# Work of the first steps of three stages moved ahead of the stage bounds: key weights, value step, block norm

### What is the reference?

```python
def xattn(hidden_states, ctx):            # (64, 32, 512), (64, 257, 256); H = 16 heads, D = 128
    q = (hidden_states @ Wq).reshape(B, Sq, H, D)
    k = (ctx @ Wk).reshape(B, Skv, H, D)
    v = (ctx @ Wv).reshape(B, Skv, H, D)
    q, k = rmsnorm(q, gq), rmsnorm(k, gk)
    scores = jnp.einsum('bqhd,bkhd->bhqk', q, k) * scale
    out = jnp.einsum('bhqk,bkhd->bqhd', jax.nn.softmax(scores, axis=-1), v)
    return out.reshape(B, Sq, H * D) @ Wo

x = x + xattn(_layernorm(x), ctx)
x = x + attn(_layernorm(x))               # 16 heads of 32: x @ Wqkv.T, softmax, @ Wproj.T + bproj
x = x + ffn(_layernorm(x))                # 8 experts, the best 2 for each row
```

### What was edited?

In `queries`, the key weights are loaded once its first block has its own weights split, and are split one piece a step in its last block; then the first context tile and the last context rows are loaded (the rows twice over instead of a padding with zeros) and the rows are split. The wait for the stores of `queries` moves into `attend`, ahead of its first load of queries. In `attend`, the norm factors of the last rows are turned amid the first keys, the order of the small work on VectorE and GpSimd is another, and in the first sample the next sample's first keys come before the turn of the factors. The first two groups of Wo are loaded in the middle of `attend`, and the wait for its stores moves into the DMA queue of `project_values`. There the first step is split by heads. The norm of the first self-attention block, and the load of the first piece of its weights, move into the last block of `project_values`. The last rows of the projection weights are loaded after all pieces are split.

The core of the diff, in the order of the file:

```diff
-        piece = [mem.sbuf(f"piece{i}", [P, H * D]) for i in range(2)]
+        piece = [mem.sbuf("piece0", [P, H * D]), early]
...
+                    if first:
+                        sp.wait_ge(w_lo, PIECES)
+                        for n in range(KN):
+                            sp.dma_start(keys_raw[n], wk_rows[n]).then_inc(keys_in, 16)
+                    if last:
+                        sp.wait_ge(keys_lo, KN)
+                        sp.dma_start(early[:, 0:ctx_t.shape[2] * ctx_t.shape[3]],
+                                     ctx_t[0].rearrange("p c s -> p (c s)")).then_inc(ctx_t_ahead, 16)
+                        for j in range(P // B):
+                            sp.dma_start(last_raw[:, :, j * B:(j + 1) * B],
+                                         last_t.rearrange("(c p) b -> p c b", p=P)).then_inc(last_in, 16)
                 each_block(sp, block_of)
                 store(BLOCKS - 1, HG - 2)
                 store(BLOCKS - 1, HG - 1)
-                for s in stored:
-                    sp.wait_ge(s, 16 * CC * BLOCKS * HG // 2)
...
+                def keys_high(n):
+                    act.wait_ge(keys_in, 16 * KN)
+                    act.activation(keys_half(n, 0), keys_raw[n], ACT.Copy).then_inc(keys_hi, 1)
...
+                        if last:
+                            keys_high(n)
...
+                def keys_low(n):
+                    dve.wait_ge(keys_hi, n + 1)
+                    dve.tensor_tensor(keys_half(n, 1), keys_raw[n], keys_half(n, 0).bitcast(F32),
+                                      ALU.subtract).then_inc(keys_lo, 1)
...
+                        if last:
+                            keys_low(n)
...
+                dve.wait_ge(last_in, 16 * P // B)
+                dve.tensor_copy(last_hl[0][:, :, :], last_raw).then_inc(last_hi, 1)
+                dve.wait_ge(last_hi, 1)
+                dve.tensor_tensor(last_hl[1][:, :, :], last_raw, last_hl[0][:, :, :].bitcast(F32),
+                                  ALU.subtract).then_inc(last_lo, 1)
                 turn_and_read_out(None, (BLOCKS - 1, HG - 1, False))
...
+    QUERIES_STORED = 16 * CC * (B // 8) * HG // 2
+    LAST_AT = 6
+    TURN_AT = 4
...
-                sp.dma_start(piece[0][:, :, :], wk_rows[0]).then_inc(piece_in[0], 16)
-                sp.wait_ge(padded, 1)
-                sp.dma_start(last_in[:, :, 0:B], last_t.rearrange("(c p) b -> p c b", p=P)).then_inc(last_loaded, 16)
-                for n in range(1, KN):
-                    sp.dma_start(piece[n][:, :, :], wk_rows[n]).then_inc(piece_in[n], 16)
-                load_ctx_t(0, 0)
                 load_ctx_t(0, 1)
+                for s in queries_stored:
+                    sp.wait_ge(s, QUERIES_STORED)
                 load_q(0, 0)
...
+                        for place, rows in wo_ahead:
+                            sp.dma_start(place, rows).then_inc(wo_loaded, 16)
                 by_pairs(sp, one, 2)
                 store(B // 2 - 1, 1)
-                for s in stored:
-                    sp.wait_ge(s, 16 * B // 2)
                 sp.wait_ge(u_loaded, 16 * 2 * CC)
+                sp.wait_ge(wo_loaded, 16 * len(wo_ahead))
...
-                    turn_factors(i, k)
-                    if within(i, k + 1):
+                    if within(i, k - 1):
+                        turn_factors(i, k)
+                        if within(i, k + 1):
+                            keys(i, k + 1, range(0, 1))
+                        pe.wait_ge(out_copied, CC * b)
+                    else:
                         keys(i, k + 1, range(0, 1))
-                    if within(i, k - 1):
-                        pe.wait_ge(out_copied, CC * b)
+                        turn_factors(i, k)
+                        keys(i, k + 1, range(1, 2))
...
-                pe.wait_ge(last_lo, 1)
                 for n in range(KN):
-                    pe.wait_ge(wk_lo, n + 1)
                     last_keys(n)
-                keys(0, 0, range(UNITS))
+                keys(0, 0, range(TURN_AT))
                 pe.wait_ge(keys_root, 1)
                 pe.transpose(ps_scores[0:H, HG - 1, SPARE:SPARE + P], last_rstd[:, :],
                              ident[:, :]).then_inc(turned, 1)
+                keys(0, 0, range(TURN_AT, LAST_AT))
                 pe.wait_ge(spread_made, 1)
                 pe.wait_ge(turned_lo, 1)
                 for g in range(HG):
                     done = pe.matmul(ps_turn[0][:, g * P:(g + 1) * P], spread[:, g, :], turned_parts[:, 0:P],
                                      start=True, stop=True)
                 done.then_inc(last_turned, 1)
+                keys(0, 0, range(LAST_AT, UNITS))
                 pe.wait_ge(last_kept, 1)
                 scores(0, 0)
...
-                    act.wait_ge(piece_in[n], 16)
-                    act.activation(wk_hl[0][:, :, n * BANK:(n + 1) * BANK], piece[n][:, :, :],
-                                   ACT.Copy).then_inc(wk_hi, 1)
-                for n in range(KN):
                     square(n, n % 2, n < 2)
-                squares(0, 0, range(UNITS))
+                squares(0, 0, range(TURN_AT))
                 act.wait_ge(parts_cleared, 2)
                 act.wait_ge(turned, 1)
                 act.activation(turned_parts[0:H, 0:P], ps_scores[0:H, HG - 1, SPARE:SPARE + P],
                                ACT.Copy).then_inc(turned_hi, 1)
+                squares(0, 0, range(TURN_AT, LAST_AT))
                 act.wait_ge(last_turned, 1)
                 act.activation(last_factor[:, :, :], ps_turn[0][:, :].rearrange("p (g b) -> p g b", g=HG),
                                ACT.Copy).then_inc(last_kept, 1)
+                squares(0, 0, range(LAST_AT, UNITS))
...
-                dve.wait_ge(last_loaded, 16)
-                dve.tensor_copy(last_hl[0][:, :, :], last_in[:, :, :]).then_inc(last_hi, 1)
-                dve.wait_ge(last_hi, 1)
-                dve.tensor_tensor(last_hl[1][:, :, :], last_in[:, :, :], last_hl[0][:, :, :].bitcast(F32),
-                                  ALU.subtract).then_inc(last_lo, 1)
-                for n in range(KN):
-                    dve.wait_ge(wk_hi, n + 1)
-                    dve.tensor_tensor(wk_hl[1][:, :, n * BANK:(n + 1) * BANK], piece[n][:, :, :],
-                                      wk_hl[0][:, :, n * BANK:(n + 1) * BANK].bitcast(F32),
-                                      ALU.subtract).then_inc(wk_lo, 1)
                 ctx_t_high(0, 0)
-                ctx_t_high(0, 1)
-                q_high(0, 0)
-                dve.wait_ge(last_rows_in, 16)
-                dve.tensor_copy(last_rows_hl[0][:, :], last_rows[:, :]).then_inc(last_rows_hi, 1)
-                dve.wait_ge(last_rows_hi, 1)
-                dve.tensor_tensor(last_rows_hl[1][:, :], last_rows[:, :], last_rows_hl[0][:, :].bitcast(F32),
-                                  ALU.subtract).then_inc(last_rows_lo, 1)
-                dve.wait_ge(spread_filled, 3)
-                dve.tensor_copy(spread[:, :, :], spread_f32[:, :, :]).then_inc(spread_made, 1)
                 dve.tensor_reduce(roles[:, :], ident[:, :].rearrange("p (g q) -> p q g", g=HG)[:, 0:ROLES, :], AX_X,
                                   ALU.add).then_inc(roles_drawn, 1)
                 dve.wait_ge(roles_drawn, 1)
                 for n in range(KN):
                     dve.wait_ge(keys_squared, n + 1)
                     sum_heads(last_ms[:, 4 * n:4 * n + 4], n % 2)
-                for u in range(UNITS):
-                    dve.wait_ge(keys_squared, unit(0, 0, u) + 1)
-                    sum_heads(k_ms[:, u // KN, u % KN * 4:u % KN * 4 + 4], u % 2)
+                dve.wait_ge(spread_filled, 3)
+                dve.tensor_copy(spread[:, :, :], spread_f32[:, :, :]).then_inc(spread_made, 1)
+
+                def first_sums(units):
+                    for u in units:
+                        dve.wait_ge(keys_squared, unit(0, 0, u) + 1)
+                        sum_heads(k_ms[:, u // KN, u % KN * 4:u % KN * 4 + 4], u % 2)
+
+                first_sums(range(2))
+                q_high(0, 0)
+                first_sums(range(2, 3))
+                dve.wait_ge(last_rows_in, 16)
+                dve.tensor_copy(last_rows_hl[0][:, :], last_rows[:, :]).then_inc(last_rows_hi, 1)
+                first_sums(range(3, TURN_AT))
+                dve.wait_ge(last_rows_hi, 1)
+                dve.tensor_tensor(last_rows_hl[1][:, :], last_rows[:, :], last_rows_hl[0][:, :].bitcast(F32),
+                                  ALU.subtract).then_inc(last_rows_lo, 1)
                 dve.wait_ge(roles_made, 1)
                 dve.wait_ge(parts_cleared, 2)
                 dve.wait_ge(turned_hi, 1)
                 dve.tensor_tensor(turned_parts[Q:Q + H, 0:P], ps_scores[0:H, HG - 1, SPARE:SPARE + P],
                                   turned_parts[0:H, 0:P].bitcast(F32), ALU.subtract).then_inc(turned_lo, 1)
+                first_sums(range(TURN_AT, LAST_AT))
+                ctx_t_high(0, 1)
```

(149 more changed lines are left out.)

65 lines of the change are left out of this document (35 added, 30 removed).

### What did one profiled run look like?

How to read it: one execution, slowest core, us unless ns; L and a number is a source line. 1 busy time by engine, 2 the same in 40 slices (tenths; PEclk the granted TensorE clock), 3 DMA queues, 4 the chain that set the end, 5 groups by cost and what they waited for, 6 DMA issues and landing times. The chain is left out here.

```text
span 2455.7 us, 43469 instructions
## 1 busy us (share of the span) xinstructions
PE 2320.4 (94%) x13811; PEld 1995.9 (81%) x13811; DVE 1546.6 (63%) x3997; ACT 1156.2 (47%) x2256; POOL 1123.3 (46%) x961
## 2 busy tenths in 40 slices
PE   6999969999999999999999999979998999868997
PEld 5888857888888888888888888768887888657986
DVE  6555545666666666666666666654444766766664
ACT  4333334555555555555555555543332344315764
POOL 3444435666656665666666665500000111125775
PEclk9999989999999999999999999989999999968999
DMA  4433351222222222222222222465552000624665
GB/s 144 131 120 111 117 163 52 91 90 78 78 85 94 80 78 78 91 90 78 78 87 94 78 78 79 136 187 140 151 139 86 23 2 6 259 89 86 112 114 84
DMA packets 212747, 242.71 MB, mean 99 GB/s; under 512 B 11200, under 2 KB 162752, under 8 KB 211392
## 3 DMA queue, kind: packets, MB, share of 16 engines
q1 hardware_dynamic: 202368, 217.59, 27.8%
q0 software_dynamic: 10304, 24.12, 5.7%
HBM read 153.39 MB, written 88.28 MB: 98 GB/s over the span
## 5 line engine op out<-in xcount | busy, mean ns | idle before, releaser
L907 DVE TENSOR_REDUCE a_k_ms<-a_k_sq 128x4 f32<-128x512 f32 x512 | 344.3, 683 | 137.3 <-ACT a_k_sq L837 135.6
L837 ACT ACTIVATE a_k_sq<-a_ps_keys 128x512 f32<-128x512 f32 x516 | 308.0, 597 | 255.0 <-PE a_ps_keys L23 200.9
L21 PE MATMUL a_ps_keys<-a_wk_hi,a_ctx_t_hi 128*128 128x512 f32 x1024 | 411.1, 402 | 4.7 <-ACT a_k_sq L837 4.7
L23 PE MATMUL a_ps_keys<-a_wk_hi,a_ctx_t_lo 128*128 128x512 f32 x1024 | 405.4, 396 | 0.0
L22 PE MATMUL a_ps_keys<-a_wk_lo,a_ctx_t_hi 128*128 128x512 f32 x1024 | 403.5, 394 | 0.0
L1064 POOL TENSOR_TENSOR a_k_rstd<-a_k_var,all_minus_half 128x16 f32<-128x16 f32 x128 | 372.1, 2907 | 10.4
L1043 POOL TENSOR_TENSOR a_q_lo<-a_q_in,a_q_hi 128x1024 fp32r<-128x1024 f32 x64 | 161.2, 2519 | 260.1 <-DVE a_q_hi L951 260.1
L21 PEld LDWEIGHTS a_ps_keys<-a_wk_hi,a_ctx_t_hi 128*128 128x128 f32 x1024 | 192.8, 188 | 46.0 <-issue 5.1
L23 PEld LDWEIGHTS a_ps_keys<-a_wk_hi,a_ctx_t_lo 128*128 128x128 f32 x1024 | 192.4, 188 | 46.3
L22 PEld LDWEIGHTS a_ps_keys<-a_wk_lo,a_ctx_t_hi 128*128 128x128 f32 x1024 | 193.9, 189 | 40.2
L849 ACT ACTIVATE kept_x_res<-a_ps_turn 128x512 f32<-128x512 f32 x128 | 74.9, 585 | 238.5 <-PE a_ps_turn L810 238.5
(11 more groups left out here) (318 smaller groups left out, 6641.9 us busy)
## 6 DMA issues: line engine op xcount, KB each, us to landing
scores_scratch<-q_staged SPq DMA_DIRECT2D x64, 512.0 KB, 4.1
a_q_in<-scores_scratch SPq DMA_DIRECT2D x64, 512.0 KB, 3.3
values_scratch<-kept_x_res SPq DMA_DIRECT2D x64, 512.0 KB, 3.0
ahead_u_in<-values_scratch SPq DMA_DIRECT2D x64, 512.0 KB, 5.1
a_ctx_t_in<-in_ctx_t SPq DMA_DIRECT2D x64, 258.0 KB, 3.5
a_rows_in<-in_ctx_rows SPq DMA_DIRECT2D x64, 256.0 KB, 3.2
all_raw<-in_experts SPq DMA_DIRECT2D x8, 1473.5 KB, 11.4
q_x_in<-in_x SPq DMA_DIRECT2D x8, 512.0 KB, 5.6
```

What stands on the lines that cost most here:

```text
L21: pe.matmul(out, left_hi, right_hi, start=first, stop=False)
L23: return pe.matmul(out, left_lo, right_hi, start=False, stop=last)
L837: act.activation(k_sq[place][:, :], ps_keys[place][:, :], ACT.Square, scale=float(P) ** -0.5).then_inc(keys_squared, 1)
L907: dve.tensor_reduce(out, k_sq[place][:, :].rearrange("p (h d) -> p h d", h=4), AX_X, ALU.add).then_inc(keys_summed, 1)
```

### How long did it take before?

| what | value |
|---|---|
| median of 3 runs | 2455.87 us (2453.86 to 2456.26) |
| the profiled execution | 2457.36 us, span 2455.7 us, mean granted clock 0.971 |
| TensorE busy in matmuls | 2320.4 us, 94% of the span |
| VectorE, ScalarE, GpSimd busy | 1546.6, 1156.2, 1123.3 us |
| DMA | 242.71 MB, mean 99 GB/s |

### Faster or slower?

New time over old: 0.9853, so faster.

The kernel with the change takes 2418.32 us (median of 4 runs, 2417.51 to 2421.46), the kernel before 2455.48 us: a ratio of 0.9853, 95% interval 0.9841 to 0.9866, or 37 us less.

A forecast was written before the change was run, and what follows sets the result against it. TensorE, 94% busy, was taken to bound these stages, its waits hiding nothing else. First bound 14.5 us, second 6 plus 1 us and third 6.2 us gave about 28 us less, so 2428 us, range 2419 to 2440 us.

The forecast's parts named there:

- First bound: Between queries and attention: shorter TensorE stops and half clock regained, less 1 us for moved splits; 14.5 us saved.
- stop of 14.1 us: TensorE's wait for the split key weights after the query stage: to become about 3.5 us, 10.5 us saved.
- the one of 4.7 us: TensorE's wait, shortly after the key weights, for sums VectorE makes late: 2.5 us saved by putting sums before other small work.
- half clock: TensorE at clock 0.50 for 6 us behind the first bound: with a short stop most of 3 us returns, counted 2.5 us.
- The wait for the query stage's stores: After VectorE's last read-out at 343.8 us, the queue's wait for last stores delays the next stage to 349.98 us.
- The splits put into the last query block: Key weights' split in the last query block adds work to half-idle ScalarE and VectorE: charged 1 us.
- Second bound: Between attention and value projection: 6 us from the split first step plus 1 us for output weights, 7 us saved.
- The stop of 8.8 us: TensorE's wait for the split first step of the values: to become about 3 us, 6 us saved.
- the 1 us for output weights loaded ahead: At the second bound: loading the output projection's weights ahead saves 1 us.
- Third bound: Between value projection and self-attention: norm and first weight piece ready, about 1.8 us of the 8.0 us stays; 6.2 us saved.
- The strongest way to the other side: Moved splits and reordered first sample stall TensorE, later weight pieces eat all 28 us: about 2457 us; chance slower 0.02.

### Why was the prediction right in direction and too small by a quarter?

The forecast was 28 us less from three bounds between stages, the measured gain 37 us. The main cause of the gain is the first bound, between queries and attention, where VectorE's first sum of squared keys now starts 20.6 us earlier: with the change there alone the kernel took 2431.55 us instead of 2455.19 us, 23.6 us less of 37.

- **First bound, forecast 14.5 us, measured 23.2 us (to the turn of sample 1's factors): this is the step that failed.** I said that none of TensorE's waits hid anything else, and priced each by itself: 10.5 us of the stop of 14.1 us (for the split key weights), 2.5 us of the one of 4.7 us (for sums that VectorE makes), 2.5 us for half clock. But they were one chain, and it ran through VectorE. Its first sum of squared keys came at 368.89 us, behind the split of the key weights, of two context tiles, of the first queries and of the last rows. With the stop of the kernel before filled by matmuls that nothing reads, TensorE kept full clock behind it, 1.00 instead of 0.50, and only waited longer for that sum, which came at 368.93 us. The kernel took 2454.84 us against 2455.23 us; the interval of the ratio still allows 3.7 us less, but the sum and the turn of sample 1's factors (410.05 us, 410.19 before) did not move. The change brings the sum to 348.34 us, 20.6 us earlier, and takes some 2.7 us of stops and slow matmuls from what follows: 23.2 us.
- Two parts of the change made that: what is brought ahead of the bound (key weights, last rows, first context tile, and the store wait moved), and the new order of the opening. With the first but the opening in its old order the kernel took 2430.44 us, 12.1 us more than with both: the sum then came at 356.94 us, behind two loads. The new order alone was not run. I had read the reordering as 2.5 us, since the wait that names it is 4.7 us long.
- **The wait for the query stage's stores**, which I saw as the cause of the late start, is part of it: put back into the changed kernel it costs 4.9 us (2423.25 us), a stop of 6.9 us instead of 2.8 us with half clock for about 5 us behind it. Sample 1's factors are turned 7.3 us later; the stop began 0.9 us later and is 4.1 us longer, and the 2.2 us that are left go along with the half clock, so that here it seems to count. The stop that stays was forecast at 3.5 us and is 2.8 us.
- **The splits put into the last query block**, charged with 1 us, cost 0.14 us in the first pair of traces: VectorE's last read-out came at 343.27 us instead of 343.13 us. Six executions with these splits have it between 342.61 and 344.22 us, two without at 343.00 and 343.13 us, so the cost is under the spread, some 0.4 us by the means.
- **Second bound, between attention and value projection, forecast 7 us, measured about 3 us: a second term that was sized wrong.** From the last copy of the attention to the last addition of the values, three executions of the old code took 282.6, 284.2 and 286.5 us, four of the new 279.7 to 282.7 us; by the means 2.9 us, and the two ranges touch. No run changed this bound alone; the kernel with the first bound alone and the one with the first two bounds differ by 0.8 us (2431.55 and 2430.71 us, the latter from 2423.56 to 2432.94 us). The stop of 8.8 us, for the split first step of the values, became 4.4 us, not 3 us, and the 1 us for output weights loaded ahead didn't come: TensorE's waits for them are 5.0 us in sum, 4.3 us before (4.1 to 5.7 us in four executions of the new code, 2.7 to 5.3 us in three of the old). In the one queue of loads the values for the fourth step stand behind the third piece of those weights, which is asked for only when the first is split; with the two exchanged a wait of 3.6 us for the weights was gone in the trace, and the time fell by 1.05 us, less than the runs differ among themselves. What keeps the second bound at 3 us stays open.
- **Third bound, between value projection and self-attention, forecast 6.2 us, measured 6.3 us** from the last addition to the first copy of values; the mechanism was as said: the stop of 8.0 us for the first normalised block is 1.5 us, while the next one, for the split of the first block, grew from 1.5 to 2.6 us. With norm and first weight piece put back that stretch was 6.4 us longer.
- **Not forecast: 3.2 us in the attention loop.** Each pair of samples takes 0.1 us less, 37.95 instead of 38.05 us, about half of it in the first six matmuls behind the loop's head (1.48 instead of 1.53 us in one pass), the rest spread over the first of the two samples. It is there too with the first bound alone, and with the old order of the opening, and not with the stop filled, where all else is the kernel before. So it comes with the changed code of the first two stages, not with the order of the opening. What of it does this was not tried.

The strongest way to the other side, that the moved splits stall the last query block and the later pieces turn into new waits, did not come true: the splits cost less than the executions differ, and the waits for the later pieces of the output weights are 5.0 instead of 4.3 us in sum.

### What carries over to other kernels?

Where the engine that bounds the kernel stands still several times in a row, don't price its stops one by one: find the mark on the engine that feeds it (here VectorE's first sum), list what stands ahead of it in that engine's queue, and forecast how much earlier that mark comes. Loading ahead is worth its full price only if what comes first on the critical chain also stands first in each queue; here what was brought ahead gave 12.4 us at the bound and the order, on top of it, another 10.9 us. And half clock behind a stop costs no time where another engine ends later, as VectorE did here.

### What did the runs show of the hardware?

- Half clock need not cost anything. After an idle stretch of 14.1 us TensorE ran at a granted clock of 0.50, 1.2 GHz, for 6 us, and keeping it at 1.00, 2.4 GHz, with filler matmuls left VectorE's first sum where it was (368.93 and 368.89 us). After a stop of 2.8 us the clock stayed at 1.00; after stops of 6.9 us and 6.0 us it was at 0.50. The Trainium skill, "TensorE: Matmul & The Clock Gate", Part 1: The HAM clock gate, says that the throttled state is the default and that activity releases it; the filled stop agrees: its granted clock was 1.00 until the next real stop, of 6.0 us.
- Small VectorE instructions grow long beside GpSimd. The subtraction that makes the low half of the 64 last rows took 0.40 us in the kernel after, where GpSimd had only a short addition in hand, and 2.44 and 2.46 us (kernel before, and the changed one with the old order) while GpSimd subtracted the queries' high half. The lines, 0.40 us from the kernel after, and GpSimd's subtraction from the kernel before:

```profile
359.64 0.40 DVE L1062 TENSOR_TENSOR a_last_rows_lo<-kept_x_res,a_last_rows_hi 64x256 fp32r<-64x256 f32 x1
365.51 2.39 POOL L1043 TENSOR_TENSOR a_q_lo<-a_q_in,a_q_hi 128x1024 fp32r<-128x1024 f32 x1
```

An addition of 128x1 took 1.28 us beside GpSimd's subtraction of the context tile in the kernel after, and 0.16 us in the kernel before, with GpSimd idle. In the kernel before some of this lay on the chain to the first sum. The Trainium skill, "GPSIMD Engine Reference", section 1, Specifications, says that GpSimd's SBUF interfaces are shared with VectorE, with contention for VectorE instructions in a 2-port performance mode or with two SBUF inputs. For two inputs these traces agree. Copies with one input were longer there as well: that of the queries took 1.78 us in the kernel before and 0.68 us in the one after, that of the last rows 1.38 us in the kernel before and 0.28 us in the changed one with the old order; no trace shows in which mode they ran.
- The same code of the value stage took 279.7 to 282.7 us in four executions of different kernels, and the old code 282.6 to 286.5 us in three, so a part worth 1 to 4 us can hide in the median of a kernel.
